# A long convolution whose shifted input copies are transferred, and a training step with one matmul moved

### What is the reference?

```python
z = jnp.einsum('bth,eh->bet', x, w_in) + b_in[None, :, None]
za, zb = (z[:, :h, :], z[:, h:, :])
ca = _causal_dw_conv(za, w_a, b_a)          # K = 32, padding K - 1 on the left
cb = _causal_dw_conv(zb, w_b, b_b)
gated_a = ca * jax.nn.sigmoid(cb)
gated_b = cb * jax.nn.sigmoid(ca)
cat = jnp.concatenate([gated_a, gated_b], axis=1)
return jnp.einsum('bet,he->bth', cat, w_out) + b_out[None, None, :]
```

```python
def _mlp(params, h):
    W1, b1, W2, b2 = params
    return jax.nn.silu(h @ W1 + b1) @ W2 + b2
def loss_fn(params, k_t, v_t):
    return jnp.mean((_mlp(params, k_t) - v_t) ** 2)
def step(params, kvt):
    k_t, v_t = kvt
    g = jax.grad(loss_fn)(params, k_t, v_t)
    new_params = tuple((p - LR * gp for p, gp in zip(params, g)))
    return (new_params, None)
params, _ = jax.lax.scan(step, (W1, b1, W2, b2), (k, v))
```

### What was edited?

From the second block on, z is computed once, in two matmuls of 128 rows, into a flat tile that also holds the 31 tokens before the block; SyncE then issues eight transfers a block, which write the four shifted copies of each half into one of two z tiles. The first block still makes its copies with matmuls, and is also computed flat, for its last tokens. `cP`, `gated`, z and flat have two buffers each. TensorE's order becomes: turn and inputs of the next block, taps of the first half, output of the block before, taps of the second half. The columns of `c_in` are reordered so that the flat rows lie group by group in the transfers. VectorE makes the tap table after its first statistics, and the first inputs no longer wait for it. In the diff the removed lines of `long_conv` (they stand in the kernel above) and the new semaphores are left out. In the training the matmul of L2597 is moved behind the transpose of the error.

```diff
--- before.py
+++ after.py
@@ -38,7 +38,7 @@
     ("eye", P), ("l0_qkv", 3 * P), ("l0_proj", P),
     ("m_ln1w", 1), ("m_ln1b", 1), ("m_ln2w", 1), ("m_ln2b", 1), ("m_conv", 3),
     ("m_q", P), ("m_qr", P), ("m_k", P), ("m_kr", P), ("m_v", P), ("m_proj", P), ("m_router", NE),
-    ("c_in", 2 * P), ("c_inb", 8), ("c_taps", 64), ("c_diag", 32), ("c_ba", 1), ("c_bb", 1),
+    ("c_in", 2 * P), ("c_inb", 2), ("c_inb4", 8), ("c_taps", 64), ("c_diag", 32), ("c_ba", 1), ("c_bb", 1),
     ("c_out", 2 * P), ("s_fc", FF), ("s_proj", FC * P),
     ("g_q", P), ("g_k", P), ("g_v", D * P), ("g_m1", 32), ("g_bm1", 1), ("g_m2", P), ("g_bm2", 1),
     ("g_proj", D * P), ("g_fc", FF), ("g_cp", FC * P),
@@ -1529,157 +1529,188 @@
 
 def long_conv(nc, M):
 
...
     G = 8
     PADW = CK - 4
+    HIST = CK - 1
     with ExitStack() as ctx:
         S = Scratch(nc, ctx, "l2")
         front, tail = Front(S, M.front_bank, pad=3), Tail(S)
         zP = [S.ps(f"zP{k}", [P, BL]) for k in range(2)]
...
+        cP = [[S.ps(f"cP{b}{k}", [P, BL]) for k in range(2)] for b in range(2)]
         yP = S.ps("yP", [P, TB, P])
         taps = S.sb("taps", [P, 2 * 4 * 8, 32])
...
+        flat = [S.sb(f"z_flat{b}", [P, 2, HIST + BL]) for b in range(2)]
+        z = [S.sb(f"z{b}", [P, G, PADW + BL]) for b in range(2)]
         hb = S.sb("half_bias", [P, 2])
         th = S.sb("tanh", [P, 2, BL])
         sg = S.sb("sigmoid", [P, 2, BL])
...
+        ga = [S.sb(f"gated{b}", [P, 2, BL]) for b in range(2)]
         s_zP = S.sem("z_in_psum")
...
+        s_z = [S.sem(f"z_copies_loaded{i}") for i in range(NB)]
         s_cP = S.sem("conv_in_psum")
         s_th = S.sem("tanh_ready")
         s_ga = S.sem("gated_ready")
         s_set = S.sem("set_up")
...
         own_dve = S.sem("own_dve")
...
         with nc.Block() as block:
+            @block.sync
+            def _(sp):
+                for i in range(1, NB):
+                    sp.wait_ge(s_flat, 2 * i + 2)
+                    if i >= 2:
+                        sp.wait_ge(s_cP, 2 * (i - 1))
+                    for half in range(2):
+                        for a in range(4):
+                            sp.dma_start(z[i % 2][32 * a:32 * a + 32, half * 4:half * 4 + 4, :],
+                                         flat[i % 2][:, half, HIST - PADW - a:HIST + BL - a]).then_inc(s_z[i], 16)
+                for i in range(1, NB):
+                    sp.wait_ge(s_z[i], 128)
...
             @block.tensor
             def _(pe):
...
+                def first_inputs():
+                    pe.wait_ge(front.ready, 1)
+                    for n in range(G):
+                        if n >= 2:
+                            pe.wait_ge(s_first, n - 1)
+                        w = M.w("c_in", n // 4 * P, P).rearrange("p (c n) -> p c n", n=4)[:, :, n % 4]
+                        for a in range(4):
+                            last = pe.matmul(zP[n % 2][32 * a:32 * a + 32, :], w, front.hT[:, 3 - a:3 - a + BL], start=True, stop=True)
+                        last.then_inc(s_zP, 1)
...
+                def inputs(i):
                     pe.wait_ge(front.ready, i + 1)
...
+                    if i > 0:
+                        pe.wait_ge(s_flat, 2 * i)
+                    else:
+                        pe.wait_ge(s_first, G)
                     for half in range(2):
...
+                        pe.matmul(zP[half][:, :], M.w("c_in", half * P, P), front.hT[:, 3:3 + BL], start=True, stop=True).then_inc(s_zP, 1)
...
+                def conv(i, half):
+                    if i == 0:
+                        pe.wait_ge(s_edge, 3 * half + 3)
+                    if half == 0 and i > 0:
+                        pe.wait_ge(s_z[i], 128)
+                        if i >= 2:
+                            pe.wait_ge(s_ga, 2 * (i - 1))
+                    for m in range(8):
+                        for n in range(4):
+                            last = pe.matmul(cP[i % 2][half][32 * n:32 * n + 32, :], taps[:, (half * 4 + n) * 8 + m, :],
+                                             z[i % 2][:, half * 4 + n, PADW - 4 * m:PADW - 4 * m + BL],
+                                             start=(m == 0), stop=(m == 7), skip_group_check=True)
+                    last.then_inc(s_cP, 1)
...
+                def output(i):
+                    pe.wait_ge(s_ga, 2 * i + 2)
+                    if i > 0:
+                        pe.wait_ge(tail.norm.done, i)
                     for j in range(TB):
                         for half in range(2):
...
+                            pe.matmul(yP[:, j, :], ga[i % 2][:, half, j * P:(j + 1) * P], M.w("c_out", half * P, P),
                                       start=(half == 0), stop=False)
                         last = pe.matmul(yP[:, j, :], M.ones[0:1, :], M.row("c_bout"), start=False, stop=True)
                     last.then_inc(tail.y, 1)
 
...
+                front.carried_pe(pe)
+                pe.wait_ge(s_pad, 2)
+                first_inputs()
+                inputs(0)
+                pe.wait_ge(s_set, 3)
+                for i in range(NB):
+                    front.pe(pe, M, i + 1)
+                    if i + 1 < NB:
+                        inputs(i + 1)
+                    conv(i, 0)
+                    if i > 0:
+                        output(i - 1)
+                    conv(i, 1)
+                output(NB - 1)
 
             @block.scalar
             def _(act):
+                def inputs(i):
+                    if i > 0:
+                        front.act(act, i)
+                        if i >= 3:
+                            act.wait_ge(s_z[i - 2], 128)
+                        act.wait_ge(s_flat, 2 * i)
+                        act.copy(flat[i % 2][:, :, 0:HIST], flat[1 - i % 2][:, :, BL:BL + HIST])
+                    for half in range(2):
+                        act.wait_ge(s_zP, G + 2 * i + half + 1)
+                        act.activation(flat[i % 2][:, half, HIST:HIST + BL], zP[half][:, :], ACT.Identity,
+                                       bias=M.w("c_inb", half, 1)).then_inc(s_flat, 1)
...
                 act.activation(hb[:, 0:1], M.w("c_ba"), ACT.Copy, scale=0.5).then_inc(s_set, 1)
                 act.activation(hb[:, 1:2], M.w("c_bb"), ACT.Copy, scale=0.5).then_inc(s_set, 1)
...
                 front.act(act, 0)
...
+                for n in range(G):
+                    act.wait_ge(s_zP, n + 1)
+                    act.activation(z[0][:, n, PADW:PADW + BL], zP[n % 2][:, :], ACT.Identity,
+                                   bias=M.w("c_inb4", n, 1)).then_inc(s_first, 1)
+                inputs(0)
+                act.wait_ge(s_set, 3)
+                for i in range(NB):
+                    if i + 1 < NB:
+                        inputs(i + 1)
                     for half in range(2):
                         act.wait_ge(s_cP, i * 2 + half + 1)
...
+                        if i > 0:
+                            act.wait_ge(s_ga, 2 * i)
+                        act.activation(th[:, half, :], cP[i % 2][half][:, :], ACT.Tanh, scale=0.5, bias=hb[:, half:half + 1]).then_inc(s_th, 1)
 
             @block.gpsimd
             def _(pool):
...
+                pool.memset(front.hT[:, 0:3], 0.0).then_inc(s_pad, 1)
+                pool.memset(z[0][:, :, 0:PADW], 0.0).then_inc(s_pad, 1)
                 front.carried_pool(pool)
...
+                front.pool(pool, M, 1)
+                for half in range(2):
+                    pool.wait_ge(s_first, 4 * half + 4)
+                    if half == 0:
+                        pool.wait_ge(front.norm.inv, 2)
+                    else:
+                        pool.wait_ge(s_edge, 3)
+                    for a in range(1, 4):
+                        pool.memset(z[0][32 * a:32 * a + 32, 4 * half:4 * half + 4, PADW:PADW + a], 0.0).then_inc(s_edge, 1)
+                pool.wait_ge(s_edge, 6)
+                for i in range(NB):
+                    if i + 2 <= NB:
+                        front.pool(pool, M, i + 2)
+                    if i > 0:
+                        tail.pool(pool, M, i - 1)
+                tail.pool(pool, M, NB - 1)
 
             @block.vector
             def _(dve):
+                own = Chain(dve, own_dve)
                 diag = M.w("c_diag").rearrange("p (a c) -> p a c", a=1).broadcast_to([P, 64, 32])
+                front.carried_dve(dve)
+                front.stats(dve, M, own, 1)
                 dve.tensor_tensor(taps[:, :, :], M.w("c_taps").rearrange("p (n a) -> p n a", a=1).broadcast_to([P, 64, 32]),
                                   diag, ALU.mult).then_inc(s_set, 1)
...
+                front.apply(dve, M, own, 1)
+                for i in range(NB):
+                    if i + 2 <= NB:
+                        front.stats(dve, M, own, i + 2)
+                        front.apply(dve, M, own, i + 2, after=i + 2)
+                    if i > 0:
+                        tail.dve(dve, M, own, lambda j: yP[:, j, :], i - 1)
                     for half in range(2):
```

(75 more changed lines are left out.)

### What does the profiler show before the change?

How to read it: one execution, slowest core, us unless ns; L and a number is a source line. 1 busy time by engine, 2 the same in 40 slices (tenths; PEclk the granted TensorE clock), 3 DMA queues, 4 the chain that set the end, 5 groups by cost and what they waited for, 6 DMA issues and landing times. The chain is left out here.

```text
span 1759.6 us, 25337 instructions
## 1 busy us (share of the span) xinstructions
PE 1255.4 (71%) x8946; PEld 721.3 (41%) x8946; DVE 1094.5 (62%) x2570; ACT 615.9 (35%) x1423; POOL 324.9 (18%) x390
## 2 busy tenths in 40 slices
PE   1323141789999999599979975378744788888766
PEld 0111121333333333366653334144522577787625
DVE  6888472789999990145452348587756455555444
ACT  1111131468788889122213212111111333332222
POOL 4445320000000000000001111133311123233211
PEclk7555575799999999699999988688876999989879
DMA  3000355200000000100000000000000000000000
GB/s 132 0 0 0 70 66 70 35 2 2 2 2 1 2 2 2 72 1 1 0 1 1 0 1 1 0 1 1 0 0 1 1 1 1 1 1 1 2 0 24
DMA packets 12735, 22.09 MB, mean 13 GB/s; under 512 B 1105, under 2 KB 11666, under 8 KB 12050
## 3 DMA queue, kind: packets, MB, share of 16 engines
q1 hardware_dynamic: 9170, 17.52, 4.2%
q10 hardware_dynamic: 3456, 3.15, 1.5%
HBM read 13.12 MB, written 1.05 MB: 8 GB/s over the span
## 5 line engine op out<-in xcount | busy, mean ns | idle before, releaser
L1231 DVE TENSOR_REDUCE l1b_max_parts<-l1b_ringA 128x2 f32<-128x1024 f32 (+4 forms) x288 | 318.3, 1161 | 25.3 <-PE l1b_ringA L1056 10.1
L1181 ACT ACTIVATE l1b_probs<-l1b_ringB 128x512 f32<-128x512 f32 x351 | 192.8, 618 | 39.0 <-PE l1b_ringB L1096 25.1
L1160 PE MATMUL front_bank<-l1b_probs,l_v_ones 128*32 128x256 f32 (+2 forms) x2176 | 168.8, 393 | 1.8 <-ACT l1b_probs L1191 0.8
L486 POOL TENSOR_TENSOR l_prod<-l_pr,l_qkv 128x2048 f32<-128x2048 f32 x16 | 86.3, 5391 | 71.2 <-ACT l_pr L441 71.2
L1506 DVE TENSOR_TENSOR l1d_act<-l1d_silu,l1d_vP 128x512 f32<-128x512 f32 x64 | 43.7, 688 | 73.7 <-ACT l1d_silu L1431 72.1
L161 PE MATMUL front_bank<-weights,l_front_out 128*128 128x128 f32 x92 | 18.8, 340 | 84.6 <-ACT l_front_out L354 57.4
L1069 PE MATMUL l1b_ringA<-l_kT,l_qT 64*128 64x512 bf16 x384 | 74.6, 387 | 5.0 <-DVE l1b_max_parts L1231 3.8
L1431 ACT ACTIVATE l1d_silu<-l1d_gP 128x512 f32<-128x512 f32 x64 | 38.2, 597 | 114.1 <-PE l1d_vP L1400 114.1
L1096 PE MATMUL l1b_ringB<-l_qT,l_kT 64*128 64x512 bf16 x351 | 70.6, 385 | 10.0 <-ACT l1b_probs L1181 7.8
L1160 PEld LDWEIGHTS front_bank<-l1b_probs,l_v_ones 128*32 128x32 f32 x2176 | 46.2, 108 | 66.2 <-issue 29.6
L1258 POOL CAST l1b_neg_max_parts<-l1b_neg_max 128x16 bf16<-128x16 f32 x16 | 3.2, 198 | 377.1 <-DVE l1b_neg_max L1236 377.1
(11 more groups left out here) (441 smaller groups left out, 2899.5 us busy)
## 6 DMA issues: line engine op xcount, KB each, us to landing
l_qT<-l_parts ACTq DMA_DIRECT2D x48, 64.0 KB
l_kT<-l_parts SPq DMA_DIRECT2D x48, 64.0 KB
weights<-in_w_dram SPq DMA_DIRECT2D x1, 2759.0 KB, 11.9
l1a_rope<-in_rope_dram SPq DMA_DIRECT2D x1, 2048.0 KB, 11.3
l_expert_weights<-in_experts_w_dram SPq DMA_DIRECT2D x1, 2048.0 KB, 7.5
l_kT<-in_pads_dram SPq DMA_DIRECT2D x2, 512.0 KB, 17.1
l_qT<-in_pads_dram SPq DMA_DIRECT2D x2, 512.0 KB, 23.7
l_expert_weights<-in_experts_w_dram SPq DMA_DIRECT2D x1, 1024.0 KB, 9.6
```

Source lines behind the costliest of these rows:

```text
L486: pool.tensor_tensor(prod2[j % 2][:, :].rearrange("p (h d g) -> p h d g", h=H, d=D), pr[:, j % 2, :].rearrange("p (h a g) -> p h a g", h=H ...
L1160: last = pe.matmul(oP[32 * j:32 * j + 32, a:b], M.Vg[:, kt, g * GH + j, :], PT[:, kt % TB, j, a:b], start=kt == 0, stop=kt == TB * qc + TB ...
L1181: last = act.activation(PT[:, k % TB, 2 * p + e, :], src[:, :], ACT.Exp, scale=scale)
L1231: dve.tensor_reduce(dst, src, AX.X, ALU.max).then_inc(s_max, 1)
```

### How fast was the old version?

| | us |
|---|---|
| median of 3 runs (1754.35 to 1767.84) | 1760.89 |
| profiled execution | 1761.38 |
| its span in the profile | 1759.6 |
| one block, first tap matmul to next (931.90 to 958.66) | 26.76 |
| PE busy in it | 26.07 |
| training, the stretch 1385 to 1660, PE busy / DVE busy | 275.00, 240.23 / 154.06 |
| PE, DVE, ACT, POOL busy over the span | 1255.4, 1094.5, 615.9, 324.9 |

### What was expected?

It took TensorE to limit the convolution and one chain the training loop: 1761 - 12 (convolution) - 11 (training) = 1738 us, 1730 to 1752 in 8 of 10 cases; faster by over 1% 0.63, within 1% 0.33, slower 0.04.

### Did it help?

New time over old: 0.985, so faster.

The changed kernel takes 1734.01 us (median of 4, 1732.35 to 1735.49) against 1763.43 us (median of 4, 1754.35 to 1767.84): a ratio of 0.985 with a 95% interval of 0.9815 to 0.9885. (The ratios of this study are not quotients of the two medians, which would be 0.983 here.) The forecast was 1738 us. Two later sets of runs of the kernel before, 25 and 19, had medians of 1763.64 and 1762.84 us, with single times from 1750.80 to 1771.77.

A forecast was written before the change was run, and what follows sets the result against it.

The forecast's parts named there:

- The training step: Training loop: without the moved matmul ahead, G starts 0.17 us earlier in 48 steps, about 0.2 in 16: 11 us gained.
- The work in a convolution block: Convolution, TensorE: a block falls from 26.76 to 21.4 us, three times; first taps about 3.6 us later; net 12 us gained.
- The transfers: Convolution's shifted copies by DMA: 2.2 MB a block in 10 to 13 us, inside 16 us left, later ones 20.
- The rival: Convolution copies at half the weights' rate, 24 us and more; taps wait 8, 4, 4 us, PE's clock falls; about 1762 us.

### Why was the prediction right in its sum, and where a term missed?

The forecast was 1761 - 12 (convolution) - 11 (training) = 1738 us, and 1734.01 us was measured. The main cause of the gain is what the forecast named, less work for TensorE in the convolution and a shorter chain in a training step, 9 and 11.5 us of the 28.5 between the two profiles; with the training changed alone the kernel took 1752.44 us, with the convolution alone (and its longer weights) 1746.65 us, against 1763.64. But a third part of equal size, 11 us in the profiles, was not in it: transfers of an untouched layer became faster. It more than covers what the convolution fell short, and that the time came so near to the forecast is in part luck.

- **The training step.** It was said that the matmul on the error starts late because the moved matmul stands ahead of it, and that without it G, the last step of the chain, would wait for another VectorE instruction, M2, instead: 0.17 us in each of 48 steps and 0.2 in the 16 first ones, 11 us. That held: G follows M2 by 0.20 us, a middle step takes 2.65 us instead of 2.84, and from first to last G it is 255.9 instead of 267.4 us. In the changed kernel with this matmul alone put back it was 269.2 us.
- **The work in a convolution block.** It was said that a block falls from 26.76 to 21.4 us and that the first one starts 3.6 us later. The third block came 21.5 us after the second, and the first taps start 16.3 us after the layer's first instruction (924.0 - 907.7) instead of 12.8 (931.9 - 919.1): 3.5 us later. Left out of the sum was the last block, which has no inputs of a next one to make: between the third block's taps and its own stands only the turn, 0.6 us when nothing else is waited for, instead of 3.3. Without waits for transfers the layer took 107.4 us, 15.8 less than the 123.2 before, and not 12.
- **The transfers.** Here the step failed: 2.2 MB a block were put at 10 to 13 us, by the rate of the weights' load (2759 KB in 11.9 us), and so inside the 16 us that the second block leaves. They took 20 us in each of the three blocks, with all DMA engines busy and 124 GB/s moved. The slack was 16.4 us for the second block, 24.3 for the third and 18.1 for the fourth (from the issue of the first copy to where PE would have been ready), and not 16 and twice 20: the second block's taps waited 3.59 us and the fourth's 1.67. With a semaphore for each half's four copies these waits were gone and the layer took 107.4 us instead of 114.3; 5.3 us of that are the two waits, the price of the mis-sized term; so the layer gained 9 us and not 12. The weights come from DRAM; the copies go from SBUF to SBUF, and the profile before had such transfers, the attention's query and key copies at 68 and 71 GB/s with the DMA engines busy 0.58 of the time. An estimate from that row, 71 / 0.58 = 122 GB/s for busy engines, would have given 2.2 MB / 122 GB/s = 18 us. It is a bound and not a rule: the same row of the changed kernel, 87 GB/s at 0.57, gives 153 GB/s and 14 us.
- **The rival.** It was said that at half the weights' rate the taps would wait about 8, 4 and 4 us and the time would end at 1762 us. The rate was indeed half of it, but the waits were 3.6, 0 and 1.7 us. The rival's condition came true and its price was three times too high: it assumed 24 us for a block's copies, and they needed 20, the third block had 24.3 us of slack, and PE's clock, which was to fall in the waits, stayed at 1.00.
- **What was not seen.** The copies of the queries and keys, 600 us ahead of the convolution, went at 87 GB/s instead of 68 and 71, so the attention's first row maximum came 7 us and a later wait of TensorE in it 11 us earlier. That follows the place of the tiles, which by their sizes moved up by 32 bytes behind a longer weight tile. With only two unused columns added to the kernel before, its median fell from 1763.64 to 1756.95 us and the copies ran at 83 and 84 GB/s; with eight more columns in the changed kernel, which puts the tiles back within 64 bytes, the median rose from 1734.01 to 1744.44 us; with ten in the kernel before it was 1766.26 us, and the copies ran at 64 and 67 GB/s. The place shifts the odds rather than setting each run: with the tiles in the old place, single executions still spread by 17 to 23 us, and the fastest of those ten of the changed kernel had 75 and 83 GB/s. The first of these comparisons is inside its noise taken alone (ratio 0.9957 to 1.0011); together, medians, rates and the way back agree. Single times say the same: with the old instructions all 10 executions in the new place stayed under 1760 us, and 24 of the 58 in the old place did. Why the place matters was not isolated.

Kernels with a weight tile of the same length, so with every tile in the same place, separate the intended changes from the shift. With the tiles in the old place within 64 bytes (ten unused columns in the kernel before, eight in the changed one) the medians were 1766.26 and 1744.44 us, 21.8 apart; in the new place they were 1756.95 and 1734.01, from separate sets of runs, 22.9 apart. So by the medians the two intended changes are worth 22 to 23 us, near the forecast's 12 + 11 (the two profiles show 9 + 11.5 for them), and the shift is worth 7 to 10 us on top. The forecast also started from 1761 us, 2 to 3 us below the medians of the kernel before (1762.84 to 1763.64); as the two errors have opposite signs, 1738 us was missed by only 4.

### What carries over to other kernels?

Price a transfer by a row of the same kind: one within SBUF by others within SBUF, as GB/s divided by the DMA share, not by a load from DRAM, and give it a wide range: here two such rows gave 18 and 14 us for what took 20. If one wait covers several transfers, give each part of the data that is used by itself a semaphore of its own; here that took two waits of 5.3 us away without moving a byte less. And when a change makes a tile early in memory longer or shorter, compare the stages that it doesn't touch: put the same number of unused columns into the old kernel before crediting the difference to the edit.

### What did the runs show of the hardware?

Copies within SBUF kept the 16 DMA engines busy 0.99 of the time and moved 124 GB/s, with rows of 2160 bytes and 32 partitions written by each transfer. The Trainium skill's page "SBUF — State Buffer", section "Door 1: The DMA port swizzle (why `[64,N]` ≈ `[32,N]`)", states that 32 partitions reach only half of the 16 ports, and gives 189 GB/s for them in a transfer of 1 MiB. The trace agrees in direction, as the copies of 270 KB had about half the rate of a load from DRAM that wrote 128 partitions (2760 KB in 12.2 us), and lies lower still; no run here wrote more partitions at a time, so the ports were not shown to be the cause.

The rate of many small copies within SBUF (rows of 1 KB, 64 KB each) went with a shift of all tiles by 32 bytes: 64 to 71 GB/s in three executions of the old place, 75 and 83 in a fourth, and 80 to 94 in four executions of the new one, always at a DMA share of 0.57 or 0.58. In these traces, between 265 and 299 us, a row of 1 KB held its DMA engine for 131 to 140 ns on average in the three, 115 in the fourth, and 103 to 109 in the four of the new place. The Trainium skill's page "DMA: Bandwidth & Descriptors", section "How a descriptor splits into AXI transactions", states that a descriptor which starts off a multiple of 256 bytes also fetches the unused bytes in front of it. No run here tests that, as no trace has an address.
TensorE's clock fell at the end of the layer in both kernels. PE stood still for 2.7 us behind the last taps of the changed kernel, and the output after it ran at a granted clock of 0.51, so at the 1.2 GHz level nearly throughout, and took 7.5 us; in the kernel before it was 2.1 us, and then 6.9 us at 0.56. The three outputs inside the layer, at 1.00, took 4.2 us each. Standing still did not lower the clock each time: behind the wait of 3.59 us for the second block's copies it stayed at 1.00.
